# Mixer and mixture-of-experts layer on one core: order of SyncE's row loads, place of the input's moments, place of the convolution's spill

## The diff under test

Order of three things in the loop.

The loads of `x_in` (chunk q + 2) and `x_res` (chunk q - 1), which SyncE issued at the head of pass q, are issued in its loop over the states: `x_res` behind the `bb` and `cc` of state 0, `x_in` behind those of state 3. Their waits go with them. VectorE's `moments_in`, four statistics and four aggregations of `x_in`, goes from state 12, behind the first scan, to state 7, behind the second scan and behind `moments_mid`. GpSimd's `keep_spill`, three small operations, goes from state 7 to state 8, so that `b_times_du` of state 8 and `c_times_h` of state 6 stand ahead of it; ScalarE still waits for it in state 7.

```diff
@@ SyncE
-                        if ahead and q + 2 > 0:
-
-                            evacuated(sp, q - 1, "xnT1")
-                            sp.dma_start(x_in[:], x_rows[row_of(q + 2)]).then_inc(x_loaded, 16)
-                        if post:
-
-
-                            sp.wait_ge(x1_stored, q * 16)
-                            sp.dma_start(x_res[:], x_rows[row_of(p)]).then_inc(xres_loaded, 16)
                         if units:
                             sp.wait_ge(b_stored, (q + 1) * 16)
                         for s in range(NS):
...
+                            if post and s == 0:
+
+                                sp.wait_ge(x1_stored, q * 16)
+                                sp.dma_start(x_res[:], x_rows[row_of(p)]).then_inc(xres_loaded, 16)
+                            if ahead and q + 2 > 0 and s == 3:
+
+                                evacuated(sp, q - 1, "xnT1")
+                                sp.dma_start(x_in[:], x_rows[row_of(q + 2)]).then_inc(x_loaded, 16)
@@ GpSimd
-                            if pre and s == 7:
+                            if pre and s == 8:
                                 keep_spill(q, nxt)
@@ VectorE
-                                if ahead and s == 12 and i == 0:
+                                if ahead and s == 7 and i == 1:
                                     moments_in()
```

## What the kernel has to compute

```python
# x: (2, 2048, 256); D_INNER 512, D_STATE 16, D_CONV 4
def attn(inputs):                       # inputs = layernorm(x)
    x, z = split(inputs @ W_in)
    x = silu(causal_depthwise_conv(x, conv_w) + conv_b)
    dt_in, B, C = split(x @ W_x, [256, 272])
    dt = softplus(dt_in @ W_dt + b_dt)
    # for every step l: state = exp(dt * A) * state + dt * B * x     (16 states for each channel)
    #                   y[l]  = sum over states of state * C + x
    return (y * silu(z)) @ W_out
x = x + attn(layernorm(x))
x = x + experts(layernorm(x))           # 16 experts, each takes its 256 best tokens; gelu; weighted scatter
```

## Where the time went without the edit

| what | value |
|---|---|
| median of 3 runs | 1386.91 us (1385.84 to 1394.95) |
| profiled execution: time, span | 1396.91 us, 1395.2 us |
| busy share of the span: PE, DVE, ACT, POOL | 70%, 83%, 56%, 75% |
| scans `h` on DVE | 512, 637.3 us in all, mean 1269 ns; idle before them 138.0 us, of it 95.0 us for POOL's `db` |
| products `db` on POOL | 128, mean 4535 ns |
| products `h` by `cc` on POOL | 128, mean 1820 ns; the wider form 2.36 us (at 533 us) |
| loads of `bb` / `cc` / `x_in` / `x_res` | 256 KB, 128 KB, 512 KB, 512 KB each |

### One profiled run, no edit

How to read it: one execution, slowest core, us unless ns; L and a number is a source line. 1 busy time by engine, 2 the same in 40 slices (tenths; PEclk the granted TensorE clock), 3 DMA queues, 4 the chain that set the end, 5 groups by cost and what they waited for, 6 DMA issues and landing times. The chain is left out here.

```text
span 1395.2 us, 15727 instructions
## 1 busy us (share of the span) xinstructions
PE 980.4 (70%) x5193; PEld 682.4 (49%) x5193; DVE 1159.1 (83%) x1518; ACT 778.7 (56%) x1372; POOL 1048.6 (75%) x580
## 2 busy tenths in 40 slices
PE   4836857775877497748865777877666633799996
PEld 1324435443644363435434444644544513599995
DVE  3068879996998799969988999999999458799995
ACT  3545545674557356735764675567555220388884
POOL 1288779887988798878969889989998110378884
PEclk9968877996899699969986997999676655999998
DMA  3031221212121212131212131112122060367762
GB/s 111 2 91 55 53 60 57 67 60 73 57 72 44 84 58 72 34 94 57 74 64 67 52 102 49 58 61 90 55 74 69 16 257 0 93 223 252 250 194 33
DMA packets 72902, 116.30 MB, mean 83 GB/s; under 512 B 11723, under 2 KB 50293, under 8 KB 68597
## 3 DMA queue, kind: packets, MB, share of 16 engines
q1 hardware_dynamic: 65396, 106.38, 23.4%
q0 software_dynamic: 7168, 8.66, 3.3%
q10 hardware_dynamic: 256, 0.26, 0.1%
HBM read 101.64 MB, written 13.37 MB: 82 GB/s over the span
## 5 line engine op out<-in xcount | busy, mean ns | idle before, releaser
L894 DVE TENSOR_TENSOR_SCAN h<-dx,carry,db 128x512 f32<-128x512 f32 x512 | 637.3, 1269 | 138.0 <-POOL db L462 95.0
L462 POOL TENSOR_TENSOR db<-du,bb 128x2048 f32<-128x2048 f32 x128 | 580.4, 4535 | 55.2 <-DMA bb<-b_scratch 54.4
L634 ACT ACTIVATE dx<-dt,a_sb 128x512 f32<-128x512 f32 x512 | 346.6, 688 | 321.2 <-DVE h L894 320.6
L725 PE MATMUL hT<-ident,h 128*128 128x128 f32 x1280 | 230.7, 324 | 255.4 <-DVE h L894 152.8
L725 PEld LDWEIGHTS hT<-ident,h 128*128 128x128 f32 x1280 | 167.9, 163 | 347.3 <-DVE h L894 206.3
L472 POOL TENSOR_TENSOR h<-h,cc 128x1024 f32<-128x1024 f32 (+1 forms) x128 | 232.9, 1820 | 30.0 <-ACT carry L628 29.9
L851 DVE SCALAR_TENSOR_TENSOR y<-hT,c_tok,y 128x512 f32<-128x512 f32 x296 | 214.3, 726 | 0.1
L743 PE MATMUL acc<-ident,h 128*128 128x128 f32 x768 | 124.9, 307 | 43.9 <-POOL h L472 43.9
L743 PEld LDWEIGHTS acc<-ident,h 128*128 128x128 f32 x768 | 106.8, 161 | 72.9 <-POOL h L472 46.4
L818 PE MATMUL mm<-u,w_x_sb 128*128 128x512 f32 (+1 forms) x192 | 94.9, 642 | 16.0 <-ACT u L552 16.0
L1391 POOL DMA_INDIRECT xe<-xhat_dram,idx_all x32 | 42.1, 1315 | 84.1 <-POOLq L1077 69.7
(11 more groups left out here) (203 smaller groups left out, 1573.9 us busy)
## 6 DMA issues: line engine op xcount, KB each, us to landing
bb<-b_scratch SPq DMA_DIRECT2D x128, 256.0 KB, 3.5
raw<-in_L_ffn_fc_weight_dram SPq DMA_DIRECT2D x32, 1024.0 KB, 6.6
cc<-b_scratch SPq DMA_DIRECT2D x128, 128.0 KB, 3.0
x_in<-in_L_attn_inputs_dram SPq DMA_DIRECT2D x8, 512.0 KB, 3.9
x_res<-in_L_attn_inputs_dram SPq DMA_DIRECT2D x8, 512.0 KB, 5.0
out_dram<-x_res SPq DMA_DIRECT2D x8, 512.0 KB, 4.0
xhat_dram<-xhat SPq DMA_DIRECT2D x8, 512.0 KB, 4.0
b_all<-in_L_ffn_fc_bias_dram SPq DMA_DIRECT2D x1, 2048.0 KB, 20.5
```

Of the source, the lines that this page charges most:

```text
L462: pool.tensor_tensor(db[ahead_ring(q, s)][:], du[par][:], bb[s % NBB][:].unsqueeze(1).broadcast_to([P, IB, TC]), ALU.mult).then_inc(db_rea ...
L634: act.activation(dx[i % 2][:], dt[par][:, i, :], ACT.Exp, scale=a_sb[:, i, s:s + 1]).then_inc(da_ready, 1)
L725: last = pe.transpose(hT[(n - 1) % 2][:, i * P:(i + 1) * P], h[ring(q, s)][:, i, t * P:(t + 1) * P], ident[:])
L894: dve.tensor_tensor_scan(h[ring(q, s)][:, i, :], dx[i % 2][:], db[ahead_ring(q, s)][:, i, :], carry[:, par, s, i:i + 1], ALU.mult, ALU.add ...
```

## Timing with the edit

Faster: a run takes 3.3% less time than it did.

| what | before | after |
|---|---|---|
| median | 1389.68 us (4 runs) | 1343.17 us (1342.20 to 1345.82, 4 runs) |
| ratio, 95% interval | | 0.9666 [0.9626, 0.9706] |
| span of the profiled execution | 1395.2 us | 1340.5 us |
| DVE idle before its 512 scans | 138.0 us | 82.7 us |

The kernel became 46.5 us faster by the medians; the two profiled executions lie 54.7 us apart. The forecast was 1332 us, and 1343 us lies inside its range.

The account below looks back on a forecast made before the run. VectorE was taken to set the mixer's pace, waiting at pass starts for GpSimd's product. Gains of 54.4 us there and 0 to 3 us in state 7, about 55 us, gave 1332 us, between 1321 and 1346 us 8 times in 10.

Parts of the forecast that it names:

- the row is there before GpSimd needs it, and only its product stays exposed, 1.3 us a head: Pass heads in the mixer: B's first row lands before GpSimd has made du; VectorE still waits about 1.3 us.
- the heads of the five passes give 46.2 us: Start of the five passes that load both inputs: VectorE's waits behind GpSimd's idle time for the row, 46.2 us gained.
- the first pass gives 8.2 us: Start of the first pass: its own wait of 8.18 us for the row of B goes, 8.2 us gained.
- in state 7 the later spill and the moments cancel, 0 to 3 us of gain: State 7: spill and sigmoid block about 1.5 us later, moments fill VectorE's wait; nearly cancelling, 0 to 3 us gain in all.
- the sum, 55 us, and the time, 1332 us: Whole kernel: 54.4 us from pass starts plus 0 to 3 us, about 55 us, giving 1332 us; routing and experts unchanged.
- The way to a slower kernel: Mixer: sigmoid block slips 6.9 us in seven passes, row 8 us in five; 1421 us; slower by over 1% given 0.03.

## Afterwards

### Why the prediction was right in its cause and 11 us off in its size

**The main cause.** The kernel became faster because SyncE no longer held back the first row of B of a pass. SyncE issues its DMAs in program order. Before, it waited at the head of a pass for the evacuation of the last turned input (`xnT1`), issued two loads of 512 KB and only then the row. GpSimd's product waited for the row, and VectorE's first scan of the pass for the product: 8.75, 9.59, 9.48, 10.51 and 8.78 us at the heads of five passes, 47.1 us in all, and 7.2 us after the change. With the loads alone moved the kernel took 1340.65 us against 1392.12 us; with everything but the loads moved it took 1388.57 us against the same 1392.12 us. With the loads moved but the wait left at the head it took 1375.32 us: the wait is about three quarters of the loss at the heads (29.2 us), the two loads between it and the row the rest (10.4 us, about half of it their issuing and half a later landing of the row).

**Step: the row is there before GpSimd needs it, and only its product stays exposed, 1.3 us a head.** Right. GpSimd's idle time ahead of `db` fell to 1.6 us over the span, and VectorE waits 1.43 to 1.44 us at each of the five heads.

**Step: the heads of the five passes give 46.2 us.** Too large by some 6 us. The prediction took GpSimd's wait for the row as the gain. What counts is VectorE's wait, and that went from 47.1 to 7.2 us, 39.9 us. At the one head that was read closely the two agree (GpSimd waited 9.23 us, VectorE's wait fell by 9.07 us); at the other four GpSimd waited 0.8 to 2.0 us longer than VectorE gained.

**Step: the first pass gives 8.2 us.** Right for the execution that it was read from, a little low: the first scan starts at 71.17 instead of 80.23 us, 9.1 us earlier. In a second trace of each kernel it starts at 72.05 instead of 77.05 us, only 5.0 us earlier.

**Step: in state 7 the later spill and the moments cancel, 0 to 3 us of gain.** About right for the two together, wrong in what would have been best. The sigmoid block waits 1.9 us for the spill, near the 1.5 us expected; VectorE waited 1.29 us for `dx` there in spite of the moments. Not foreseen was that the product by `cc`, now ahead of the spill, brings the turned states earlier: VectorE's waits for `hT` fell from 10.2 to 4.6 us, and are 13.1 us with the spill alone put back; but with the loads alone moved they are 6.6 us, so the spill's place is not all of it. With the spill alone put back the kernel took 1337.43 us against 1343.57 us, and the traces show 4.2 to 5.8 us less waiting of VectorE, so its move cost some 4 to 6 us beside the other two. With the loads moved, moments and spill together gained nothing (1340.65 us without them): the moments' gain, some 3 us by these times (1340.65 to 1337.43 us) and not clear of their spread, was lost again by the spill.

**Step: the sum, 55 us, and the time, 1332 us.** The sum agrees with the pair of traces: VectorE's idle time before its scans fell by 55.3 us, namely 9.7 us in the first pass, 37.5 us in the other waits for `db`, 2.5 us for `dx` and 5.6 us for `hT`; the span fell by 54.7 us, and the part behind the mixer stayed (290.5 and 290.2 us). That it agrees is partly luck: the heads that were taken too large and the waits for `hT` that were left out offset each other. What failed is the subtraction. The waits came from an execution of 1396.91 us and were taken off a median of 1386.91 us. From its own execution the forecast would have been 1341.9 us; the profiled execution after the change took 1342.20 us. In a second trace of each kernel that idle time fell by 48.8 us and the span by 49.8 us, so the waits give the gain of the execution in which they are read. Median against median the gain was 46.5 us and, with more runs, 49.3 us, since the kernel before is by its medians (1389.68, 1392.12 and 1392.89 us) 4 to 7 us faster than in that profile.

**The way to a slower kernel** (the sigmoid block 6.9 us later in seven passes, the row behind the later `x_in` load 8 us later in five) did not come about. The sigmoid block slipped by 1.9 us and not by 6.9 us, because GpSimd had stood idle there before; the row issued behind the later `x_in` load held nobody up, as GpSimd's 1.6 us show.

### What to carry to other kernels

On an engine that issues DMAs in order, put the small load that the next work waits for ahead of large loads that are needed late, and above all ahead of their semaphore waits; here the wait cost nearly three times what the two loads themselves did. Size such a gain by the wait of the engine that sets the pace, with what stays exposed behind it subtracted each time, and take it off the time of the execution in which it was read. When a change has several parts, time each: one part here cost some 4 to 6 us under a gain of 49 us.

### What the runs showed that was not expected

The spread went with the loads. Over 24 runs the kernel before took 1385.56 to 1398.73 us, and with only the moments and the spill moved 1381.30 to 1396.56 us (10 runs). With the loads behind the rows it was 1341.86 to 1345.82 us (8 runs), and with the loads alone moved 1338.33 to 1342.85 us (4 runs). Two traces of each kernel show a part of it. With the loads at the head the first row waits for the evacuation of the last turned input; this ended at 69.45 us in one execution and at 66.32 us in the other, and the first scan started 3.2 us apart (80.23 and 77.05 us). With the loads behind the rows the evacuation ended 2.4 us apart (66.78 and 69.22 us) and the first scan started only 0.9 us apart (71.17 and 72.05 us). What makes the evacuation late in one execution, and where the rest of the spread comes from, is left open.
